# The opening of a mixer and feed-forward kernel, its first analyses, first mix and first norm rewritten

## The diff under test

The opening gets code of its own on every engine, unrolled, with semaphores of its own. Taps and identity are loaded first, then x by chunks; iteration 0 keeps its x, keys and high band in the buffers that the mix reads. Diagonals for the first convolution are made on VectorE, the others on ScalarE. At the first level TensorE convolves the chunks 3 and 2, at the second level chunk 3 alone (before: 2 and 3). Edges are handled by the spans of columns instead of a multiplication. The weights are loaded by GpSimd's DMA queue straight into float16. The first mix is done in two halves of the tokens, chunks 2 and 3 on TensorE by diagonals and 0 and 1 on VectorE; the norms of the first four tiles wait for the first half, and the second half stands between their steps.

```diff
-FIRST_MIX = [("dens", 0), ("h_conv", 2), ("attend", 0), ("h_conv", 3)]
-for _c in range(NC):
-    FIRST_MIX += [("synth2", _c)] + ([("attend", _c + 1)] if _c + 1 < NC else []) + \
-                 [("synth1a", _c), ("synth1b", _c)] + ([("h_out", _c + 2)] if _c < 2 else [])
+CLOSE_PE = [("h_conv", (2, 0)), ("attend", 2), ("attend", 3), ("h_conv", (3, 0)), ("attend", 0), ("attend", 1),
+            ("low", (2, 0)), ("low", (3, 0)), ("s", (2, 0)), ("s", (3, 0)), ("h_conv", (2, 1)), ("h_conv", (3, 1)),
+            ("norm1", 0), ("low", (2, 1)), ("norm1", 1), ("low", (3, 1)), ("norm1", 2), ("s", (2, 1)), ("norm1", 3),
+            ("norm3", 0), ("s", (3, 1)), ("norm3", 1), ("norm3", 2), ("norm3", 3)]
+CLOSE_DVE = [("lowT", (0, 0)), ("attend", 2), ("lowT", (1, 0)), ("attend", 3), ("h1", 0), ("attend", 0),
+             ("sT", (1, 0)), ("attend", 1), ("sT", (0, 0)), ("lowS", (1, 0)), ("lowS", (0, 0)), ("s_add", (2, 0)),
+             ("sS", (0, 0)), ("sS", (1, 0)), ("s_add", (3, 0)), ("lowT", (1, 1)), ("h1", 1), ("lowS", (1, 1)),
+             ("norm2a", 0), ("norm2b", 0), ("sT", (0, 1)), ("norm2a", 1), ("norm2b", 1), ("sT", (1, 1)),
+             ("norm2a", 2), ("norm2b", 2), ("norm3", 0), ("lowT", (0, 1)), ("norm2a", 3), ("norm2b", 3),
+             ("lowS", (0, 1)), ("norm3", 1), ("sS", (0, 1)), ("norm3", 2), ("sS", (1, 1)), ("norm3", 3),
+             ("s_add", (2, 1)), ("s_add", (3, 1))]
...
         @block.sync
+            sp.dma_start(coef[:, :, 0:16], taps).then_inc(ld_taps, 16)
+            sp.dma_start(ident[:, :], identity).then_inc(ld_taps, 16)
+            for c in (3, 0, 1, 2):
+                sp.dma_start(xb[:, c, :], x_chan[:, 0, c, :]).then_inc(ld_x0[c], 16)
+            for c in (3, 0, 1, 2):
+                load_xa(1, c)
+            for dst, src in ((mask[:, :], block_mask), (head_of[:, :, :], head_mask),
...
         @block.tensor
+            def conv2(a):
+                pe.wait_ge(pro_out1, 2 * a + 1)
...
+                for g in range(2):
                     for k in range(4):
+                        mm = pe.matmul(ps_d[0][:, g * M2:(g + 1) * M2], diag(3, 4 * g + k),
+                                       l1_of(a)[:, 3, k:k + 2 * M2 - 1:2], start=(k == 0), stop=(k == 3))
...
+            def pro_s(at):
+                c, half = at
+                if half == 0:
+                    pe.wait_ge(pro_h1_ready, NC)
+                    pe.wait_ge(pro_low_ready, 6 if c == 2 else 8)
...
+                    for u, (src, n, k) in enumerate(todo):
+                        mm = pe.matmul(bank[:, first_col:first_col + w], syn_diag(c, n),
+                                       src[:, c, at_ + k:at_ + k + w], start=(u == 0), stop=(u == len(todo) - 1))
...
+            pe.wait_ge(ld_taps, 32)
+            for a in range(NPRO):
+                conv1(a, 3)
+                conv1(a, 2)
+                if a > 0:
+                    for c in range(NC):
+                        pro_turn(a - 1, c)
+                if a == PER_BATCH:
+                    pro_dens()
+                    pro_kv(a - 1)
+                conv2(a)
+                if 0 < a < PER_BATCH:
+                    pro_kv(a - 1)
...
+            pe.wait_ge(ld_w_gu, 16 * 8)
             iterations(pe, body)
...
         @block.scalar
-            def cast_weights(a, batch, _):
...
-                    nc.scalar.activation(w16[:, bass.ds((a * 3 + n) * PW, PW)], stage[:, n * PW:(n + 1) * PW],
-                                         ACT.Copy).then_inc(w_cast, 1)
...
+            for a in range(NPRO):
+                pro_l1(a, 0)
+                pro_l1(a, 1)
+                if a > 0:
+                    pro_keys(a - 1, 1)
+                pro_out1_copy(a, 3)
+                pro_band_firsts(a, 0)
+                pro_band_firsts(a, 1)
+                pro_out1_copy(a, 2)
+                if a > 0:
+                    pro_turn_copy(a - 1, 0)
+                    pro_turn_copy(a - 1, 1)
+                pro_band_firsts(a, 2)
+                if a > 0:
+                    pro_turn_copy(a - 1, 2)
+                    pro_turn_copy(a - 1, 3)
...
+                if 1 <= a <= 3:
+                    pro_diags(8 * (a - 1), 8)
+                pro_out2_copy(a)
+                pro_keys(a, 0)
...
         @block.gpsimd
-            pool.wait_ge(ld_const, 128)
-            for n in range(16):
-                c = 2 + n // 8
-                nc.gpsimd.tensor_tensor(diag(n), ident[:, :], coef[:, c, n % 8:n % 8 + 1].to_broadcast([P, P]), ALU.mult
-                                        ).then_inc(diag_ready, 1)
+            def load_weights(first_one, count):
+                for n in range(first_one, first_one + count):
+                    nc.gpsimd.dma_start(w16[:, n * PW:(n + 1) * PW], weights[:, n * PW:(n + 1) * PW]
+                                        ).then_inc(ld_w_gu if n < 8 else ld_w_down, 16)
+            hold(pool, pro_conv1, 2)
+            load_weights(0, 2)
...
+            hold(pool, pro_conv1, 10)
+            load_weights(8, 4)
...
         @block.vector
+            dve.wait_ge(ld_taps, 32)
+            for c in (3, 2):
+                for k in range(4):
+                    V.tensor_scalar(diag(c, k), ident[:, :], coef[:, c, k:k + 1], None, ALU.mult
+                                    ).then_inc(diag_h_ready, 1)
...
+            for a in range(NPRO):
+                pro_low1_taps(a)
+                if a > 0:
+                    pro_keys_sum(a - 1)
+                if a == PER_BATCH:
+                    pro_heads()
+                pro_band_taps(a, 0)
+                if a == PER_BATCH:
+                    dens(0, 0, 0)
+                pro_band_taps(a, 1)
+                if a == PER_BATCH:
+                    pro_kv_add(a - 1)
+                    pro_blocks()
+                pro_band_taps(a, 2)
+                if 0 < a < PER_BATCH:
+                    pro_kv_add(a - 1)
```

More of the change, by code:

```diff
@@ L102 @@
 }
[L106 to L111, removed]
@@ L112 @@
[L112 to L119 removed]
+NPRO = PER_BATCH + 1
@@ L148, in mixer_ffn @@
         zeros = sb("zeros", [P, 16])
+        scrap = sb("scrap", [P, 16])
         minus_half = sb("minus_half", [P, 1])
@@ L249, in before, with diag, syn_diag, l1_of @@
             return run
[L251 to L270, removed]
+        def diag(c, n):
+            at = ((c - 2) * 8 + n) * P
+            return diag_z[:, at:at + P]
+        def syn_diag(c, coefficient):
+            n = (c - 2) * len(SYN) + SYN.index(coefficient)
+            return diag_h[:, n * P:(n + 1) * P] if n < 16 else diag_x[:, (n - 16) * P:(n - 15) * P]
+        def l1_of(a):
+            return l1 if a % 2 == 0 else l1_odd
+        def l2_of(a):
+            return l2 if a % 2 == 0 else l2_odd
+        def h2_of(a, c):
+            return h2_in[:, c, 1:1 + M2] if a == 0 else h2[:, c, :]
+        def keys_of(a, c):
+            return q_in[:, c, 1:1 + M2] if a == 0 else keys[:, c, :]
+        def span_l1(a):
+            return (1 if a % PER_BATCH == 0 else 0), (LW - 1 if a % PER_BATCH == PER_BATCH - 1 else LW)
+        def span_half(half):
+            return (1, M1 // 2 + 2) if half == 0 else (M1 // 2 + 2, LW)
+        def span_even(half):
+            return (0, M1 // 4 + 1) if half == 0 else (M1 // 4 + 1, M2 + 1)
+        def span_odd(half):
+            return (1, M1 // 4 + 1) if half == 0 else (M1 // 4 + 1, M2 + 1)
         def first(index):
@@ L348, in after_norm2 @@
                 load_xt(j + (t + 4) // SUBS, (t + 4) % SUBS)
[L350 to L370, removed]
             def next_bands(j, batch, _):
@@ L392, in _ @@
                         ).then_inc(zero_pads, 16)
-            load_xb(0)
-            before_analyses(sp, {**steps, "out1": out1, "weights": load_weights, "kv": first_bands})
-            run(FIRST_NORM, 0, 0)
+            for t in range(DSUB):
+                after_norm2(0, 0, t)
+            hold(sp, zero_pads, 64)
             def body(i, batch, analysis, last):
@@ L556, in body, with pro_conv @@
                         down(2 * i + b, t, range(NH // 2, NH))
[L558 to L562, removed]
+            def pro_conv(banks, src, c, taps_at, span):
+                lo, hi = span
+                mid = LW // 2
+                for n, (u, v) in enumerate(((lo, mid), (mid, hi)) if len(banks) == 2 else ((lo, hi),)):
                     for k in range(4):
[L564 to L567, removed]
@@ L569, in conv2, with conv1 @@
-            def conv2(a, batch, c):
-                pe.wait_ge(low1_step, (2 * a + 2) * N_LOW1)
+                        mm = pe.matmul(banks[n][:, 0:v - u], diag(c, taps_at + k),
+                                       src[:, c, 2 * u + k:2 * (v - 1) + k + 1:2], start=(k == 0), stop=(k == 3))
+                return mm
+            def conv1(a, c):
+                if a == 0:
+                    pe.wait_ge(diag_h_ready, 4 if c == 3 else 8)
+                    pe.wait_ge(ld_x0[c], 16)
+                else:
+                    pe.wait_ge(ld_xa[c], 16 * a)
```

(181 more changed lines are left out.)

397 lines of the change are left out of this document (306 added, 91 removed).

## The program it belongs to

```python
# x: (2, 4096, 512) float32; depthwise filters of 4 taps; 16 heads of 32; hidden size 1536
low, highs = x, []
for _ in range(2):                                  # two levels of analysis
    l = dwconv(low, h_filter)[:, ::2]
    h = dwconv(low, g_filter)[:, ::2]
    highs.append(h); low = l
low = linear_attention(low, 16)                     # keys = elu(low) + 1; kv and z summed over all tokens of a batch
for h in reversed(highs):                           # two levels of synthesis (the mix)
    low = dwconv(repeat(low, 2), h_synth) + dwconv(repeat(h, 2), g_synth)
x = layernorm(x + layer_norm(x + low, gamma, beta))
gate, up = x @ (wg / 127).T, x @ (wu / 127).T       # int32 weights, dequantised
out = layernorm(x + (silu(gate) * up) @ (wd / 127).T)
```

## The kernel as it stood

| | before |
|---|---|
| median of 3 runs | 1376.99 us (1376.55 to 1377.54) |
| the profiled execution | 1377.12 us, its span 1375.3 us |
| granted TensorE clock, mean | 0.97 |
| TensorE busy | 1243.9 us (90%) |
| VectorE busy | 988.5 us (72%) |
| ScalarE busy | 684.8 us (50%) |
| GpSimd busy | 368.5 us (27%) |
| moved by DMA | 95.21 MB |

### Profiler output for the unedited kernel

How to read it: one execution, slowest core, us unless ns; L and a number is a source line. 1 busy time by engine, 2 the same in 40 slices (tenths; PEclk the granted TensorE clock), 3 DMA queues, 4 the chain that set the end, 5 groups by cost and what they waited for, 6 DMA issues and landing times.

```text
span 1375.3 us, 19299 instructions
## 1 busy us (share of the span) xinstructions
PE 1243.9 (90%) x5920; PEld 630.3 (46%) x5920; DVE 988.5 (72%) x1915; ACT 684.8 (50%) x1384; POOL 368.5 (27%) x790
## 2 busy tenths in 40 slices
PE   3997039998999989999999999999999999999998
PEld 2885025444444445444554444444444444445443
DVE  2677938988688968988489848884798478854332
ACT  2663046345753467445753466346633664366332
POOL 2001033133433044133423143304411341234101
PEclk9999559999999999999999999999999999999999
DMA  8973033000520014000410031002300130010000
GB/s 260 284 245 123 0 116 116 20 27 24 170 84 31 0 53 147 16 31 23 151 43 31 8 122 56 31 1 68 116 23 8 53 123 23 15 41 21 16 16 31
DMA packets 48467, 95.21 MB, mean 69 GB/s; under 512 B 8448, under 2 KB 25088, under 8 KB 47376
## 3 DMA queue, kind: packets, MB, share of 16 engines
q1 hardware_dynamic: 48400, 94.42, 20.8%
HBM read 69.21 MB, written 25.19 MB: 69 GB/s over the span
## 4 chain that ended last, share of the span: by engine, by line
PE 32%; DVE 32%; issue 16%; ACT 11%; POOL 7%; DVEq 0%; DMA 0%; SPq 0%; ACTq 0%; POOLq 0%
DVE s_chan L869 9%; DVE h_f L1076 6%; PE ps_down L541 5%; PE ps_down L542 5%; PE ps_gate L524 3%; PE ps_gate L525 3%; PE ps_up L525 3%; PE ps_up L524 3%; DVE low L869 3%; DVE hid L1082 3%; DVE h_mem L869 2%; PE ps_down L574 2%; ACT hid L761 2%; ACT junk L673 2%; DVE l L869 2%
## 5 line engine op out<-in xcount | busy, mean ns | idle before, releaser
L541 PE MATMUL ps_down<-w,hid 128*128 128x512 f16 x768 | 292.9, 381 | 4.9 <-DVE z L1094 4.9
L524 PE MATMUL ps_gate<-x_hi,w 128*128 128x512 f16 x768 | 292.2, 380 | 5.0 <-ACT h_f L757 2.6
L524 PE MATMUL ps_up<-x_hi,w 128*128 128x512 f16 x768 | 291.1, 379 | 3.7 <-DVE h_f L1076 3.7
L542 PE MATMUL ps_down<-w,hid 128*128 128x512 f16 x768 | 292.8, 381 | 0.0
L525 PE MATMUL ps_gate<-x_lo,w 128*128 128x512 f16 x768 | 291.9, 380 | 0.0
L525 PE MATMUL ps_up<-x_lo,w 128*128 128x512 f16 x768 | 291.1, 379 | 0.0
L761 ACT ACTIVATE hid<-h_f 128x512 f16<-128x512 f32 x192 | 120.8, 629 | 241.4 <-DVE h_f L1076 241.4
L1076 DVE SCALAR_TENSOR_TENSOR h_f<-ps_up,h_f 128x512 f32<-128x512 f32 x192 | 131.6, 685 | 114.7 <-ACT h_f L757 86.3
L1082 DVE TENSOR_TENSOR hid<-h_f,hid 128x512 f16<-128x512 f32 x192 | 138.8, 723 | 58.1 <-ACT hid L761 57.3
L524 PEld LDWEIGHTS ps_up<-x_hi,w 128*128 128x128 f16 x768 | 75.2, 98 | 97.1 <-DVE h_f L1076 7.1
L541 PEld LDWEIGHTS ps_down<-w,hid 128*128 128x128 f16 x768 | 75.5, 98 | 93.2 <-DVE z L1094 8.4
(11 more groups left out here) (108 smaller groups left out, 1802.1 us busy)
## 6 DMA issues: line engine op xcount, KB each, us to landing
xa<-x_chan SPq DMA_DIRECT2D x32, 515.0 KB, 5.7
xb<-x_chan SPq DMA_DIRECT2D x8, 2060.0 KB, 9.0
xt<-x_tok SPq DMA_DIRECT2D x64, 256.0 KB, 2.7
out<-z SPq DMA_DIRECT2D x64, 256.0 KB, 2.0
hid<-weights SPq DMA_DIRECT2D x12, 768.0 KB, 7.1
q_in<-q_scratch SPq DMA_DIRECT2D x8, 518.0 KB, 8.6
h_in<-h_scratch SPq DMA_DIRECT2D x8, 518.0 KB, 9.5
h_scratch<-h SPq DMA_DIRECT2D x8, 512.0 KB, 10.0
```

The lines of the kernel that those rows point to most:

```text
L524: pe.matmul(ps_gu[k % 2][g][:, :], w, x1_hi[:, b, c, :], start=(c == 0), stop=False)
L541: pe.matmul(ps_d[t % 2][:, :], h_hi[:, k, t * P:(t + 1) * P], w, start=(k == 0), stop=False)
L542: mm = pe.matmul(ps_d[t % 2][:, :], h_lo[:, k, t * P:(t + 1) * P], w, start=False, stop=(k == NH - 1))
```

## On the chip

Run time went down by 4.1%.

The changed kernel takes 1321.2 us, the median of four runs (1315.6 to 1323.5), against 1376.8 us: a ratio of 0.959, with a 95% interval of 0.956 to 0.962. The profiled execution is the fastest of the four: 1315.6 us, its span 1313.8 us, 61.5 us shorter than the span of before.

The account below looks back on a forecast made before the run. The prediction took the 16 feed-forward blocks, TensorE never idle for long, to set the end, so a shorter opening shifts everything behind it. Start 12, analyses 14, mix 34, norm -7 us: 53 saved, 1377 - 53 = 1324 us, range 1306 to 1346.

Parts of the forecast that it names:

- the norm: From the first mix to the first gate matmul: 36 us for 29.5, 7 lost, as the second half's mix stands between.
- The frame: Only the 203.1 us before the first gate matmul change; the 1172 us behind run untouched code, so savings arrive whole.
- the first mix: From 114.5 to 173.6 us: the norm waits for half the tokens, VectorE mixes half the chunks; 25 us, 34 saved.
- The analyses: From 20.8 to 100.4 us, TensorE-bound: half the second-level convolution moves to VectorE; 16.5 to 17 us each, about 14 saved.
- The start: Until the first convolution matmul: 8 us for 20.8, waiting only for taps, identity, one x chunk, four diagonals; 12 saved.
- strongest way to end slower: Converting weight loads on GpSimd's queue: eight pieces of 35 us each, first gate near 290 us, kernel 1464 us; slower 0.04.

## Review

### Why the prediction was right, and where it was not

The forecast was 1324 us; 1321.2 us were measured. That they lie so close is in part luck: in the profiled run the terms miss by 8.5 us in all, the norm alone by 9.1. The frame held: the feed-forward part took 1172.2 us before and 1173.0 us after, so the opening's gain arrives whole.

The main cause of the measured outcome is the first mix. It ran 59.2 us, with VectorE busy 19.8 of 20 us in the middle of it, and runs 26.3 us now, 32.9 of the 61.5 us that separate the two profiles (30.2 to 34.5, as one counts from TensorE's first convolution of the mix or from the last addition to kv); the forecast had 34. Two things carry it, as putting back either one shows. With the synthesis of chunks 2 and 3 handed back to VectorE alone, the kernel took 1337.0 us, 15.8 us more. With the norm made to wait for both halves of the tokens alone, it took 1335.3 us, 14.1 us more. Both at once were not put back. A third part stays in both of these runs and was not tried by itself: attention's first matmul came 11.1 us after the mix's first step and now comes 1.9 us after it, because the denominators are made earlier. The forecast did not name it.

The analyses were forecast to give 14 us, because half of the second-level convolution leaves TensorE, which bounds them. They gave 12.8 us, and the mechanism was shown: with the part of it that left TensorE (the chunk 2) put back there alone the kernel took 1330.5 us, 9.3 us more, and from 20 to 40 us TensorE had no gap while VectorE was half idle. One reading on the way was wrong: the forecast took 19.9 us for an analysis of before by setting the first analysis's first chunk, at 20.8 us, against the fifth's second chunk, at 100.4 us. The fifth began at 95.4 us, so an analysis took 18.7 us, and the new one takes 16.0. The total came out because the fifth analysis, which the forecast left out, gave 2.3 us too. The mean of 16.0 also hides an accident: three of the first four new analyses took 12.5 to 15.6 us, the third 21.6 us. In it ScalarE waited 8.4 us for a copy that stood on GpSimd behind four additions of beta, which the first norm needs and which had themselves waited for a load. With these additions moved behind the weight loads the fifth analysis started 4.3 us earlier, but the kernel took 1317.4 us, no clear gain: one addition of VectorE then took 5.3 us beside them, ahead of the mix.

The start was forecast at 12 us and came 14.6 us earlier in the profile. But "12 saved" as a term that stands by itself is not borne out. With the new start alone, the kernel before took 1375.5 us, 1.7 us less: TensorE started 13.8 us earlier and then waited 9.0 us for the next x, which stood in the queue behind x for the mix and three pieces of the weights. With those loads moved back as well it took 1370.7 us, 6.3 us less. So in the kernel before the start alone pays almost nothing, and with an order of loads that brings x first less than half of what it gains at the first matmul. What took the rest was not shown; later x landed late, with the DMA engines busy 0.83 and more from 20 to 100 us. The changed kernel loads x of iteration 0 once and not twice and sends the weights out on another queue, but its DMA engines are busy 0.84 to 0.98 there too, from 10 to 80 us; with the old start it was not run.

The norm was the mis-sized term with the wrong sign: the forecast gave it 36 us for 29.5, since the second half's mix stands between its steps. It took 27.4 us. Sharing costs what the forecast's argument says, but less: with the second half out of its way the norm took 23.1 us, so the sharing costs 4.3 us. The forecast did not see that the norm's own steps get shorter, from 29.5 to those 23.1 us, 6.4 us. The change interleaves its steps across tiles and splits one of them; that this is what shortens it was not tried by itself.

By the profile the sum is 61.5 us and not 53. The median run saved 55.6 us, because the profiled run is the fastest of four that spread over 7.8 us, where four runs of the kernel before spread over 1 us. In two runs whose opening has the same code up to the mix, the mix's first convolution came at 90.9 and 93.0 us for 87.2, after waits of 2.7 and 4.4 us for a chunk of x in the fourth analysis. That points to the loads as the source of the spread. With GpSimd's additions of beta moved, four runs lay within 1.6 us, which points to those additions, and they too wait for a load. No slower run of the changed kernel itself was profiled, so the source is not shown.

### What to carry to other kernels

Where one engine is full in a serial opening and another idles, splitting the work between them pays, and so does letting the next stage start on half of it: here 15.8 and 14.1 us were lost when one of the two was taken away. Whether they add was not tried. In the kernel before, a stage that started 13.8 us earlier saved 1.7 us, because the stage behind it waited 9.0 us for its input; look at what stands ahead of such inputs in the DMA queue before counting the gain. And when a period is read from two rows, the rows must mark the same step of the stage; with other marks the mix here gains 30.2 or 32.9 us.

### What the runs showed of the hardware

Additions on GpSimd held up VectorE instructions that read two inputs from SBUF. In the changed kernel the sums of keys, 0.42 us each elsewhere, took 1.5 us beside GpSimd's additions of beta, as the timelines of GpSimd and VectorE show:

```profile
36.90 7.68 POOL L1083 TENSOR_TENSOR xt<-xt,beta_b 128x512 f32<-128x512 f32 x4 [19.71 <-DMA xt<-x_tok]
...
38.77 0.41 DVE L1404 SCALAR_TENSOR_TENSOR keys<-hid,keys 128x256 f32<-128x256 f32 x1
...
39.12 1.50 DVE L1404 SCALAR_TENSOR_TENSOR keys<-hid,keys 128x256 f32<-128x256 f32 x1
...
40.55 1.48 DVE L1404 SCALAR_TENSOR_TENSOR keys<-hid,keys 128x256 f32<-128x256 f32 x1
...
43.48 1.12 DVE L1408 TENSOR_TENSOR z_sum<-z_sum,z_part 128x4 f32<-128x4 f32 x1
```

It went the other way too: the first of GpSimd's four additions took 3.43 us, the shortest 1.44 us, while VectorE's taps beside it kept their 0.74 us. When the additions of beta were moved, a VectorE addition of four columns took 5.32 us, as long as four GpSimd additions in a row (4.96 us); undisturbed it takes 0.16 us. The Trainium skill, SBUF — State Buffer, section "Who interferes with whom", says that a VectorE instruction with two SBUF inputs contends with a GpSimd instruction that reads SBUF. The 1.5 us for 0.42 agree with it. The same page, section "SBUF: two separate sides", says that the one of the two which starts first has the ports for its whole instruction. The 5.32 us go further, as VectorE had no turn between four additions; by the rows it even started 0.34 us ahead of the first, but spans on GpSimd are rough, so which was first stays open.

Loads that convert the int32 weights to float16 on GpSimd's queue landed in a median of 8.7 us (384 KB written each), against 7.1 us for the plain load of 768 KB before; the casts took 16.9 us of ScalarE before, the converting loads none. The lists of DMA issues, after and before (KB each, median us to landing):

```profile
w<-weights POOLq DMA_DIRECT2D x12, 384.0 KB, 8.7
```

```profile
hid<-weights SPq DMA_DIRECT2D x12, 768.0 KB, 7.1
```

The forecast's strongest way to end slower, 35 us for each of these loads one behind the other, was a price that no row of before showed, and it was not borne out.
